# A four-layer cross-attention kernel on one core: the norms' variance, power and Newton step move from VectorE to GpSimd

**Profiler page.** The page is one execution under the profiler, slowest core; times in us unless marked ns, Lnnn a source line. Parts: engine busy times, 40 slices in busy tenths (PEclk is TensorE's granted clock), DMA queues, the critical chain, the costliest instruction groups (busy, mean ns, idle before and its releaser), DMA issues. The chain is left out here.

```text
span 1590.2 us, 43146 instructions
## 1 busy us (share of the span) xinstructions
PE 1532.4 (96%) x18156; PEld 1353.7 (85%) x18156; DVE 988.7 (62%) x2035; ACT 859.4 (54%) x1624; POOL 394.0 (25%) x380
## 2 busy tenths in 40 slices
PE   8999999999999999999999999999989999899995
PEld 6898889988899888898889989988778988778863
DVE  7755555555587555555555774499985467855366
ACT  5544444444455444444444465677766567665475
POOL 1211011101123101110110322066652124531042
PEclk9999999999999999999999999999999999999998
DMA  5111011011001101101100000110001000000001
GB/s 206 35 35 35 1 35 35 2 35 35 22 15 35 35 2 35 34 2 35 35 18 12 28 28 1 47 36 2 29 18 65 1 28 14 18 2 27 8 21 53
DMA packets 18701, 46.13 MB, mean 29 GB/s; under 512 B 1456, under 2 KB 11712, under 8 KB 15440
## 3 DMA queue, kind: packets, MB, share of 16 engines
q1 hardware_dynamic: 14320, 39.17, 7.3%
q10 hardware_dynamic: 4192, 4.24, 0.8%
HBM read 39.21 MB, written 4.19 MB: 27 GB/s over the span
## 5 line engine op out<-in xcount | busy, mean ns | idle before, releaser
L175 PE MATMUL ps<-ch,W 128*128 128x512 f32 (+1 forms) x2592 | 601.1, 379 | 7.8 <-ACT arena L1077 3.1
L175 PEld LDWEIGHTS ps<-ch,W 128*128 128x128 f32 x2592 | 442.5, 190 | 89.8 <-ACT arena L1077 3.3
L175 PEld LDWEIGHTS ps<-W,split_arena 128*128 128x128 f32 x3084 | 393.8, 189 | 25.8 <-DVE split_arena L1048 4.6
L175 PE MATMUL ps<-W,split_arena 128*128 128x256 f32 x3084 | 407.8, 284 | 4.5 <-DVE split_arena L1048 3.0
L175 PE MATMUL ps<-W,ch 128*128 128x256 f32 x1632 | 223.1, 286 | 0.5
L175 PEld LDWEIGHTS ps<-W,ch 128*128 128x128 f32 x1632 | 203.1, 190 | 1.7 <-ACT arena L1516 1.4
L742 ACT ACTIVATE arena<-ps 64x256 f32<-64x256 f32 x256 | 97.0, 379 | 193.6 <-PE ps L655 190.6
L833 DVE TENSOR_REDUCE small<-ps 128x4 f32<-128x260 f32 x128 | 54.3, 424 | 209.7 <-PE ps L617 209.7
L210 POOL TENSOR_TENSOR arena<-arena 128x256 f32<-128x256 f32 x16 | 11.8, 740 | 586.5 <-PE ps L175 585.3
L918 DVE TENSOR_TENSOR arena<-ps,arena 128x512 f32<-128x512 f32 x128 | 88.0, 692 | 106.4 <-PE ps L175 106.1
L793 ACT ACTIVATE arena<-ps,hbias 128x512 f32<-128x512 f32 x128 | 88.1, 688 | 120.8 <-PE ps L175 120.2
(11 more groups left out here) (136 smaller groups left out, 1965.8 us busy)
## 6 DMA issues: line engine op xcount, KB each, us to landing
raw<-wpack SPq DMA_DIRECT2D x23, 1028.0 KB, 5.0
arena<-vb_in SPq DMA_DIRECT2D x16, 256.0 KB, 5.1
x_sb<-x_in SPq DMA_DIRECT2D x4, 512.0 KB, 8.1
arena<-ctxT SPq DMA_DIRECT2D x4, 512.0 KB, 8.9
spill<-x_sb ACTq DMA_DIRECT2D x1, 2048.0 KB, 11.5
arena<-spill ACTq DMA_DIRECT2D x1, 2048.0 KB, 8.8
arena<-ctx_tok SPq DMA_DIRECT2D x16, 128.0 KB, 2.1
out<-x_sb SPq DMA_DIRECT2D x7, 256.0 KB, 2.5
```

The lines of the kernel that those rows point to most:

```text
L175: last = e.matmul(dst, lhs[a], rhs[b], start=start and n == 0, stop=stop and n == 2, skip_group_check=True)
```

**Timings so far.**

| what | value |
|---|---|
| time, median of 3 runs | 1593.36 us |
| profiled execution, its own time | 1591.84 us |
| span of the profiled execution | 1590.2 us |
| TensorE, share of the span | 96% |
| VectorE | 62% |
| ScalarE | 54% |
| GpSimd | 25% |
| GpSimd, multiplication by the reciprocals (L1772) | 48 times, 2.0 us each |

**Task.**

```python
# layer with latents, keys are the 64 context tokens and the 64 latents of a sequence
q = latents @ q_w + q_b;  kv = concat([x, latents]) @ kv_w + kv_b
attn = softmax(mask(q k^T / 16));  h = (attn v) @ out_w + out_b + latents
o = h * rsqrt(mean(h**2) + 1e-6) * w                   # rms norm over 256 features
y = gelu(o @ mlp_w1 + b1) @ mlp_w2 + b2 + latents
...
# next layer, keys are the 64 context tokens
x = layer_norm(y);  attn = softmax(mask(q k^T / 4));  h = (attn v) @ cproj_w + cproj_b + y
z = h + gelu(layer_norm(h) @ fc_w + fc_b) @ proj_w + proj_b
```

**Change tried.** Variance, power and Newton's step of the planned chunks become one function on GpSimd (pool_rstd), which stands behind the multiplication of its unit; VectorE keeps the statistics and their aggregation. In the first layer x times 1/std is planned for units 15 and 16 in place of 16 and 17, and so on, and the last half goes from unit 31 into the MLP's start (NU + 2). The gelu table is loaded right behind the last exponential. In the second layer a few small column operations of VectorE run ahead, in the MLP before it (dve_columns).

```diff
--- before.py
+++ after.py
@@ -399,15 +399,19 @@
                 if self.kind != "none":
                     self.stats(e, c, (2, 3)).then_inc(self.s["st"].sem, 1)
 
-            def dve_var(self, e, c, l=0):
-
-                s, kind, g = self.s, self.kind, l * NCH + c
-                if kind != "none":
+            def dve_aggr(self, e, c, l=0):
+                s, g = self.s, l * NCH + c
+                if self.kind != "none":
                     e.wait_ge(s["st"].sem, s["st"].at(g))
                     settled(e)
                     for j in range(TPC):
                         ins = e.bn_aggr(mv[:, j, :], st6[:, j, :])
                     ins.then_inc(s["ag"].sem, 1)
+
+            def dve_var(self, e, c, l=0):
+                s, kind, g = self.s, self.kind, l * NCH + c
+                self.dve_aggr(e, c, l)
+                if kind != "none":
                     e.wait_ge(s["ag"].sem, s["ag"].at(g))
                     if kind == "rms":
 
@@ -440,6 +444,35 @@
                     e.wait_ge(s["r4"].sem, s["r4"].at(g))
                     if "nm" in s:
                         e.scalar_tensor_tensor(nmean, mv[:, :, 0], -1.0, rstd, ALU.mult, ALU.mult).then_inc(s["nm"].sem, 1)
+
+            def pool_rstd(self, e, c):
+
+                s, kind = self.s, self.kind
+                if kind == "none":
+                    return
+                e.wait_ge(s["ag"].sem, s["ag"].at(c))
+                if kind == "rms":
+                    e.tensor_tensor(ra, mv[:, :, 0], mv[:, :, 0], ALU.mult).then_inc(s["sq"].sem, 1)
+                    e.wait_ge(s["sq"].sem, s["sq"].at(c))
+                    e.tensor_tensor(rb, ra, mv[:, :, 1], ALU.add).then_inc(own_sum, 1)
+                    e.wait_ge(own_sum, next(nth_sum))
+                    e.tensor_scalar(vare, rb, self.eps, None, ALU.add).then_inc(s["var"].sem, 1)
+                else:
+                    e.tensor_scalar(vare, mv[:, :, 1], self.eps, None, ALU.add).then_inc(s["var"].sem, 1)
+                self.pool_pow(e, c)
+                e.wait_ge(s["pow"].sem, s["pow"].at(c))
+                e.tensor_tensor(ra, r0, r0, ALU.mult).then_inc(s["r1"].sem, 1)
+                e.wait_ge(s["r1"].sem, s["r1"].at(c))
+                e.tensor_tensor(rb, ra, vare, ALU.mult).then_inc(s["r2"].sem, 1)
+                e.wait_ge(s["r2"].sem, s["r2"].at(c))
+                e.tensor_scalar(rc, rb, -0.5, 1.5, ALU.mult, ALU.add).then_inc(s["r3"].sem, 1)
+                e.wait_ge(s["r3"].sem, s["r3"].at(c))
+                e.tensor_tensor(rstd, r0, rc, ALU.mult).then_inc(s["r4"].sem, 1)
+                if kind == "layer":
+                    e.wait_ge(s["r4"].sem, s["r4"].at(c))
+                    e.tensor_tensor(ra, mv[:, :, 0], rstd, ALU.mult).then_inc(own_mean, 1)
+                    e.wait_ge(own_mean, next(nth_mean))
+                    e.tensor_scalar(nmean, ra, -1.0, None, ALU.mult).then_inc(s["nm"].sem, 1)
 
             def act_x(self, e, c, half):
 
@@ -479,7 +512,7 @@
 
                 {"stats": self.dve_stats, "stats_a": self.dve_stats_a, "stats_b": self.dve_stats_b, "x": self.dve_x,
                  "x_a": self.dve_x_a, "x_b": self.dve_x_b, "lo": self.dve_lo,
-                 "bn_b": self.dve_bn_b, "var": self.dve_var, "newton": self.dve_newton,
+                 "bn_b": self.dve_bn_b, "aggr": self.dve_aggr,
                  "lo0": lambda e, c, l: self.dve_lo(e, c, l, (0,)), "lo1": lambda e, c, l: self.dve_lo(e, c, l, (1,))}[part](e, c, l)
 
             def dve_lo(self, e, c, l=0, halves=range(KT)):
@@ -535,6 +568,10 @@
                 else:
                     e.wait_ge(s["ev"].sem, s["ev"].at(g * KT + k))
                     e.activation(hT[0][:, k, bass.ds(c * CH, CH)], tn[:, k, :], ACT.Copy).then_inc(s["hi"].sem, 1)
+
+
+        own_sum, own_mean = semaphore("n_own_sum"), semaphore("n_own_mean")
+        nth_sum, nth_mean = iter(range(1, 9)), iter(range(1, 9))
 
         def static_affine(name):
             return lambda l, j: col(name, j)
@@ -1262,7 +1299,7 @@
             dve_parts, act_parts, pow_turns, turns = {}, {}, {}, {}
 
             def plan(n, c, dve_at, pow_at, act_at, turn_at):
-                for part, u in zip(("stats_a", "bn_b", "var", "newton", "lo0", "lo1"), dve_at):
+                for part, u in zip(("stats_a", "bn_b", "aggr", "lo0", "lo1"), dve_at):
                     dve_parts.setdefault(u, []).append((n, part, c))
                 if pow_at is not None:
                     pow_turns[pow_at] = (n, c)
@@ -1272,14 +1309,14 @@
                     turns[u] = (n, c, k)
 
             if own:
-                plan(norm, NCH - 1, (0, 0, 0, 0, 3, 7), None, (0, 1), (2, 6))
-                plan(nxt, 0, (12, 13, 14, 15, 19, 23), 14, (16, 17), (18, 22))
-                plan(nxt, 1, (20, 21, 22, 23, 27, 31), 22, (23, 24), (26, 30))
-                plan(nxt, 2, (28, 29, 30, 31, NU + 5, NU + 6), 30, (31, 31), (NU + 3, NU + 4))
+                plan(norm, NCH - 1, (0, 0, 0, 3, 7), None, (0, 1), (2, 6))
+                plan(nxt, 0, (12, 13, 14, 19, 23), 14, (15, 16), (18, 22))
+                plan(nxt, 1, (20, 21, 22, 27, 31), 22, (23, 24), (26, 30))
+                plan(nxt, 2, (28, 29, 30, NU + 5, NU + 6), 30, (31, NU + 2), (NU + 3, NU + 4))
             else:
-                plan(norm, NCH - 1, (0, 0, 1, 2, 6, 8), 1, (2, 3), (5, 7))
-                plan(nxt, 0, (8, 8, 9, 10, 12, 14), 9, (10, 10), (11, 13))
-                plan(nxt, 1, (12, 12, 13, 14, NU + 5, NU + 6), 13, (14, 15), (NU + 3, NU + 4))
+                plan(norm, NCH - 1, (0, 0, 1, 6, 8), 1, (2, 3), (5, 7))
+                plan(nxt, 0, (8, 8, 9, 12, 14), 9, (10, 10), (11, 13))
+                plan(nxt, 1, (12, 12, 13, NU + 5, NU + 6), 13, (14, 15), (NU + 3, NU + 4))
             mid = 2 if own else 1
 
             n_ahead = 3 if own else 1
@@ -1555,6 +1592,8 @@
                         act_use(e, use)
                     e.wait_ge(sub_done, u + 1)
                     e.activation(t[u % 3], t[u % 3], ACT.Exp, scale=scale).then_inc(exp_done, 1)
+                    if u == NU - 1:
+                        e.activation(spare, col("one"), ACT.Gelu_apprx_tanh)
                     for use in uses_of[u][max(2, n_ahead):]:
                         act_use(e, use)
                     if u >= 2:
@@ -1568,7 +1607,6 @@
                     if u == NU - 2:
                         e.wait_ge(J_in, number["kh" if own else "kc", NH - 1])
                         piece_act(e, pack + 2, nth_pack, 0)
-                e.activation(spare, col("one"), ACT.Gelu_apprx_tanh)
                 e.wait_ge(S_done, NU)
                 then.after_act(e)
 
@@ -1603,6 +1641,8 @@
                     if f == 2:
                         e.wait_ge(J_in, number["v", NH - 1, nv // 2 - 1])
                         piece_act(e, pack + 2, nth_pack, 2)
+                    for n, c, half in act_parts.get(NU + f, ()):
+                        n.act_x(e, c, half)
                     if f == 3:
                         act_hi(e, NU - 1)
                     for use in uses_of[NU + f - 1] if f >= 4 else ():
@@ -1639,13 +1679,18 @@
                 wait(e, nrm_done, w - 1)
                 e.reciprocal(inv[w % 2], total[w % 2]).then_inc(inv_done, 1)
 
-            def dve(e):
+            def dve_columns(e):
+
                 e.tensor_reduce(sel32, ident.rearrange("p (j i) -> p i j", j=4)[:, 0:4, :], axis=AX.X, op=ALU.add).then_inc(sel_done, 1)
                 e.tensor_copy(bvs[0], col(vb, 0, KT)).then_inc(b_split, 1)
                 e.wait_ge(b_split, 1)
                 e.tensor_tensor(bvs[1], col(vb, 0, KT), bvs[0].bitcast(F32), ALU.subtract).then_inc(b_split, 1)
                 e.wait_ge(sel_done, 1)
                 e.tensor_copy(sel, sel32)
+
+            def dve(e):
+                if own:
+                    dve_columns(e)
                 e.wait_ge(s_mask, 16 * 4 * layer)
                 e.tensor_scalar(maskb, raw_mask, 0.0, NEG, ALU.is_equal, ALU.mult).then_inc(mask_ready, 1)
                 e.wait_ge(mask_ready, layer)
@@ -1757,13 +1802,13 @@
                         pool_bias(e, u // UC, u % UC - 2)
                     if u in split_at:
                         pool_split(e, split_at[u])
-                    if u in pow_turns:
-                        n, c = pow_turns[u]
-                        n.pool_pow(e, c)
                     if not own and u == 12:
                         nxt.pool_row(e, 0, nxt.row)
                     if u:
                         pool_normalise(e, u - 1)
+                    if u in pow_turns:
+                        n, c = pow_turns[u]
+                        n.pool_rstd(e, c)
                 nxt.pool_row(e, mid, nxt.row)
 
             def pool_normalise(e, w):
@@ -1775,7 +1820,7 @@
             then.mid = nxt, mid
             then.after = {f: Parts(pe_behind(f) if f < 5 else nothing, act_behind(f) if f < 6 else nothing, dve_behind(f), None)
                           for f in range(7)}
```

(2 more changed lines are left out.)

**Effect.** The kernel now needs 1.2% less time.

The changed kernel takes 1572.21 us, the median of 4 runs (1572.07 to 1574.26), against 1593.1 us before (1588.36 to 1594.37): ratio 0.9875, 95% interval 0.9862 to 0.9887. The profiled execution has a span of 1570.5 us against 1590.2 us, 19.7 us less.

A forecast was written before the change was run, and what follows sets the result against it. TensorE was taken to bound the kernel, with only its stalls between units to be won. Four waits gave 9.3 us, less 1.8 us for late starts: about 7.5 us, 1585.9 us, range 1580.5 to 1592.

The forecast's parts named there:

- The sum: Over TensorE's waits: 9.3 us given back from four waits, 1.8 us taken off, about 7.5 us gained.
- 4 us from VectorE's late outputs: TensorE waits 6.5 us for banks VectorE empties late; about 4 us come back, nearly all from the second layer.
- 2 us from the power behind the multiplication: Of TensorE's 5.5 us waiting for GpSimd's multiplication, about 2 us go, in the three units with a power.
- 2.5 us at the first gelu: At the first layer's end, about 2.5 of TensorE's 3.1 us wait for the MLP's first gelu go.
- 0.8 us for the column operations: TensorE's wait of 0.8 us for VectorE's small column operations goes.
- About 0.28 us for a small operation of GpSimd: Seven small operations added per chunk on GpSimd cost about 0.28 us each, with the power some 3 us.
- The deduction of 1.8 us for late multiplications: Taken off for multiplications starting about 1 to 2 us late in a unit and waits behind those removed: 1.8 us.
- The way to a slower kernel: Seven small GpSimd operations at 1.09 us each: multiplication and x late in six places, 18 us, 1602 us; slower 0.08.

**Why the prediction was wrong.**

The direction and the engine were right, the size was not: 7.5 us were forecast, 20.9 us came. The main cause of the gain is that short operations of VectorE no longer run beside GpSimd's multiplication. Moving only variance, power and Newton's step to GpSimd gave 18.9 us. Leaving them where they were, but with Newton's part ahead of the reciprocal, which releases the multiplication, gave 14.3 us; there the step's four operations took 0.9 us in place of 3.2 us in unit 23 of the first layer. Bringing the multiplication forward until it ran beside the variance cost 5.6 us. What Newton's earlier place in VectorE's list is worth by itself no run tells.

- **The step that failed: which stalls there were, and what one costs.** The sum gave back 9.3 us from four waits of TensorE (for banks that VectorE empties, for the multiplication, for the first gelu, for the column operations), at their own length, and took off 1.8 us. Those four waits fell by 8.9 us, so their total was nearly right, with luck, since single terms were not (below). Two things were missing. Other waits fell by 4.4 us: all waits of the stretch with both layers went from 27.1 to 13.8 us, 13.3 us less. And the clock was put at nothing: the same matmuls kept TensorE busy for 6.1 us less (1532.4 to 1526.3 us). Before, its clock had fallen to 1.2 GHz for some us behind waits of 2.65, 3.14, 1.59 and 3.31 us; after, it stayed at 2.4 GHz through both layers of the profiled execution. That a long wait causes it was shown by adding three waits to the changed kernel, in the first MLP: behind 3.45 us the clock was 0.55 in a stretch of 3 us, behind 1.52 us it stayed at 1.00, and the kernel with these 10.6 us of waiting took 16.6 us more. Part of that came from elsewhere: behind a wait of 0.97 us in the first layer that kernel's clock was 0.68 over 5 us, and the changed kernel's 1.00 behind the same wait.
- **A chain left out.** The sum saw Newton's step only through VectorE's late outputs. It also held ScalarE: in the first layer x (x times 1/std) waited 2.80 us for it, and the copies behind x in ScalarE's list then held TensorE for 2.65 us, which started its longest stretch at the lower clock. Planning that x one unit later, with nothing else changed, gave 4.3 us. A row of 2.7 us among TensorE's waits named ScalarE, and it was not followed to VectorE.
- **4 us from VectorE's late outputs.** Too much for its own row: that wait fell from 6.5 to 4.0 us, 2.5 us.
- **2 us from the power behind the multiplication.** The wait for the multiplication fell by 2.5 us, and with only that order changed even from 5.5 to 2.0 us. But that kernel became 5.6 us slower, since VectorE's variance then ran beside the multiplication (1.52 us for an operation of 0.16 us) and the waits for VectorE's outputs rose from 6.5 to 9.8 us. No kernel that kept the variance on VectorE gained from the order: with Newton's step ahead of the reciprocal, the new order and the rest of the change gave 1581.36 us, against 1578.73 us without them.
- **2.5 us at the first gelu.** That wait of 3.1 us went, but with the step on GpSimd alone, the gelu table still late, it was down to 0.2 us too. The early table gave 2.8 us by itself (interval of the ratio 0.9972 to 0.9995) and nothing measurable on top of the step: 1573.62 us without table, x units and column operations, 1573.81 us with only the column operations back.
- **0.8 us for the column operations.** Right for the wait, which went. With them back the kernel took 1573.81 us, 1.6 us more by the medians, but the intervals of the two ratios overlap.
- **About 0.28 us for a small operation of GpSimd.** Right: most took 0.19 to 0.24 us, some 0.54 us, and the power 1.04 us. The deduction of 1.8 us for late multiplications was too large. They did start late, in one unit 0.77 us behind the reciprocal, but TensorE waited for only one of those behind the step, 1.05 us at the end of the first layer.
- **The way to a slower kernel,** a step so long on GpSimd that multiplication and x come late, was real. With three more powers in each chunk's step, 3.0 us, the kernel took 1590.43 us; the gain was nearly gone.

Of the 19.7 us between the two profiled spans, 13.6 us are idle time of TensorE and 6.1 us busy time, by one execution of each kernel. It stays open why a short wait is followed by the lower clock in one execution and not in another.

**What to carry to other kernels.**

Ask of each short operation what runs on GpSimd beside it: moving it ahead of the instruction that releases GpSimd can be worth as much as moving it to another engine. Price a stall of TensorE with the granted clock of the stretch behind it, and follow each wait to what held the engine that it names, since a copy can be late only for what stands ahead of it in its list. When work goes to an idle engine, its room is the time until that engine's next urgent instruction, not its idle share.

**What the runs showed of the hardware.**

Operations of VectorE on 128x4 cells that take 0.16 us took 1.52 to 1.86 us beside a GpSimd multiplication of 128x1024, and it works the other way: beside a VectorE subtraction of 128x512 in SBUF that started with it the multiplication took 2.43 us in place of 1.90 us. The Trainium skill (SBUF — State Buffer, Who interferes with whom) says that VectorE and GpSimd share a port pair, that the one which comes second blocks until the other is done, and that a VectorE operation with two inputs in SBUF contends with a GpSimd operation that reads SBUF, as a tensor_scalar can in its two-port modes; the rows agree. The first operation of Newton's step in unit 23 started 0.6 us after the multiplication did and ended with it (1144.94 and 1144.91 us), and the step's tensor_scalar once took 1.76 us in place of 0.17 us and also ended with the multiplication. VectorE's sums (tensor_reduce, 128x1024 from SBUF) took 1.21 us in all 32 units of the first layer, also where a multiplication was still running during the first 0.3 us; the same section says that on trn2 a tensor_reduce never contends.

TensorE's clock fell behind the waits of 2.65, 3.14, 3.31, 3.45 and 5.67 us. Behind shorter ones it fell at times: behind one of 1.59 us in the kernel before (0.68 from 1320 to 1325 us), but not behind the added one of 1.52 us; behind one of 1.52 us at the end of the second layer in the kernel with only the early table (0.70 and 0.62 in the two stretches of 5 us there), but not behind the same wait of 1.53 us after the change. The Trainium skill (TensorE: Matmul & The Clock Gate, HAM oscillation — how this bites in real kernels) describes a kernel that pays a slow start behind every long wait; the added waits of 3.45 and 5.67 us agree, and the drops behind waits of 0.97 to 1.59 us are not of that kind. The slow stretch also differs in length: behind the wait for the key copy the clock was 0.92, 0.50 and 0.90 from 1145 to 1160 us in the kernel before, and 1.00, 0.66 and 1.00 with only the early table, an edit that acts later. That may be why times of the kernel before, with four such places, range over 7.0 us in 21 runs (1588.29 to 1595.29), and those of the changed one over 2.2 us in 4; no run shows it.
